# Reordering the front phase, its loads and its setup, and giving one chain's products to GpSimd, in a fused LoRA-attention and Sinkhorn-mixing kernel

## The chip, the cores and the metric

One core of one Trainium2 chip runs the whole program. The metric is the device time of one execution in microseconds, as the median of several runs. Engines are named as the profile names them: PE (TensorE), DVE (VectorE), ACT (ScalarE), POOL (GpSimd), SP (the queue that issues most DMAs).

## The reference

The input x is 128 sequences of 64 rows and 1024 channels. Two stages add to it. The first is a LoRA product followed by an attention with sigmoid weights; the second is a LoRA product followed by a mixing of four streams of 256 channels with a doubly stochastic 4x4 matrix per token.

```python
x = x + attn(lora(x, A1[id1], B1[id1]))
x = x + ffn(lora(x, A2[id2], B2[id2]))

# attn: per head of 256 channels, bq, bk, bv vectors of size 256
attn = where(causal, sigmoid(4 * (xh*bq) @ (xh*bk).T / 16), 0) @ (xh*bv)

# ffn: y is the normalised input
H_res, H_pre, H_post = y @ W_res.T + .., y @ W_pre.T + .., y @ W_post.T + ..
for _ in range(50):                     # Sinkhorn on each 4x4 matrix, in logs
    u = -logsumexp(Z + v, axis=-1); v = -logsumexp(Z + u, axis=-2)
out = mix(g, exp(Z + u + v)) @ streams + softmax(H_post) * (softmax(H_pre) . streams @ W_branch)
```

All is float32. Each sequence has its own pair of adapters (8 and 64 of rank 16).

## The kernel before, in words

Rank 16 allows everything after the first LoRA product to be done in 16 dimensions; the tables that this takes (an 8-adapter table `tab_m`, an 8x64 table `tab_c`, a 64-adapter table `tab_lg` of logits and Gram blocks, `tab_av`, and `tab_t2`) are made in a **setup** from the adapters, written to DRAM and gathered per group. The 64 pairs of sequences make 16 groups of four. Front slots 0 to 15 (one a group) run the first stage and the logits; back slots 16 to 31 run the final products and store the output. Each engine has its own hand-written program; semaphores join them, and each engine runs its list in order.

**Setup.** SP issues `load_a(0)` (16 gathers of one adapter table each, `bt`, 64 KB, L301; then two loads of x, `xt`, 1 MB each, L306), then small ones, the store of `tab_m` (L319), `load_a(1)`, `tab_av` (L322), and the halves of `tab_c` (L326) with `load_a(2)` between them. ACT's queue loads `b2_tab` (4 MB, L677), two weights, and, once x of group 0 has landed, `a2_tab` (4 MB, L685). PE runs `xb(0)`, `turn(0)`, `query(0)`, `score(0)`, then `c_table` (L438), then in slot 0 `xb(1)` and `l_table`: 32 wide products for the logits (L449), 256 small ones (32 x 32) for the Gram blocks (L458), eight transposes (L466). A float32 product stands twice in the trace, each with its own weight load.

**A front slot b.** PE: `turn2(b-1)`, `xb(b+1)` in two halves (L499, 64 products into one bank), `logit(b-1)`, `branch` (in slots 4 to 13, one or two, L478), `turn(b+1)`, `query(b+1)` (L516), `attend(b)` (L546), `score(b+1)` (L531), `cross(b)` (L556). DVE: `split(b+1)` after tick group 3 (L995, waits for both halves of `xb(b+1)`), `logits(b-1)` after group 4, `minus(b,0)` and `minus(b,1)` after groups 5 and 6 (L1006), `mask(b)` after 8 (L1016), `diag_o(b)` after 9 (L1022), `u2(b)` at the end (L1032, `turn2(b)` waits for it). ACT: `magnitude`, `power`, `logarithm` (L743, L750, L756), `weight` (L762), with `turned2(b-1)` after group 1. POOL: `spread_m`, `spread_c`, `spread_l` (L1262, L1273, L1284), its half of the mask (L1293), then three gathers for later groups (L1253). POOL's mask marks each slot in the trace.

**The chains.** The Sinkhorn iterations of four groups of slots (16 pairs each) are four chains, c = 0 to 3. Chain c starts half way through slot 4c+4 and goes on with 10.1 steps ("ticks") a slot, spread over 12 tick groups in a front slot and 8 in a back slot (`rounds`). A tick is a product of the 4x4 matrices with the scale vector uv (`k_weigh`, L1076, DVE), a sum (`k_add`, L1083, DVE), a logarithm (L778, ACT) and an exponential that makes the next uv (L782, ACT). In one turn DVE does the products of all live chains, then their sums. Chains live 10.5 slots: slots 5 to 8 have one, 9 to 12 two, 13 and 14 three, 15 two, 17 and 18 three, 19 to 22 two. uv lies in a PSUM bank (`uv_bank`) or, for chain 3 before slot 20, in SBUF.

**A back slot.** PE `final` (L636, L644) and `turn_u` (L614), ACT `turned_u` (L892), DVE 8 adds (L1234), POOL four `spread_u2` (L1352) and one `attn_rows` (L1339, L1344), SP loads and stores 5.5 MB with POOL's gather.

```python
RATE = 10.1
LAG = 4.5
A_PTS, C_PTS = 12, 8
def due(c, part):
    return min(NTICK, max(0, int(RATE * (slot - 4 * c - LAG + part / pts))))
```

Of the kernel before, what the change touches and what calls it, by code (L numbers as in the profile page):

```python
# [96 lines left out]
BORROWED = ((1, 6), (2, 7))  # L97
# [10 lines left out]
def program(nc, io):  # L108
    with ExitStack() as ctx:
# [104 lines left out]
        lgs = scr[:, 1088:1344]  # L214
# [6 lines left out]
        in_con = sem("in_con"); in_ids = sem("in_ids"); in_a1 = sem("in_a1"); in_b2 = sem("in_b2", 2)  # L221
# [16 lines left out]
        s_min = sem("s_min", 2); s_exp = sem("s_exp", 2); p_ok = sem("p_ok", 2); p_ok2 = sem("p_ok2", 2)  # L238
# [39 lines left out]
        def _(sp):  # L278
# [7 lines left out]
            sp.dma_start(a1t, io["a1t"]).then_inc(in_a1, 16)  # L286
# [31 lines left out]
            sp.wait_ge(tm_made, 1)  # L318
            sp.dma_start(tab_m, mout).then_inc(tm_out, 16)  # L319
# [84 lines left out]
        def _(pe):  # L404
# [1031 lines left out]
```

## Time and profile before

| | us |
|---|---|
| median of 3 runs (lowest, highest) | 737.65 (735.1, 740.68) |
| the profiled execution: its time | 735.53 |
| the profiled execution: its span | 733.7 |
| busy: PE, DVE, ACT, POOL | 523.4, 486.9, 326.0, 202.7 |

The span is what the rows below divide up; 1.8 us of the execution's time lie outside it. Setup takes the first 88 us, the front phase ends at about 408 us, the back phase at 733.7 us.

### The profile page before, as it was taken

The numbers are of one execution on the slowest core, as the hardware profiler recorded it, in microseconds if no ns is written. First come the engines' busy times: TensorE is split into PE (matmuls) and PEld (weight loads), VectorE is DVE, ScalarE is ACT, GpSimd is POOL, SyncE is SP. The second block draws the span as 40 slices with busy tenths as digits, with TensorE's granted clock in tenths as the row PEclk, the third lists the DMA queues.
The fourth block names the chain that finished last, engine by engine and source line by source line (L and its number), as shares of the span: only waits on it lengthen the run. The fifth ranks groups of instructions, "written<-read, shape, count | busy, mean of one in ns | idle before, by whom it ended". The sixth has DMA issues, their size and how long they took to land.

```text
span 733.7 us, 15023 instructions
## 1 busy us (share of the span) xinstructions
PE 523.4 (71%) x5260; PEld 367.1 (50%) x5260; DVE 486.9 (66%) x1218; ACT 326.0 (44%) x1120; POOL 202.7 (28%) x212
## 2 busy tenths in 40 slices
PE   4387477777667867867453394857878779989996
PEld 3266356655556645655342252434444446656553
DVE  5201022256766788888998668989989899894332
ACT  0023132435555567776676443555445545441110
POOL 0110164333322233321200352211322324435330
PEclk9989566666767677786665588675697999999998
DMA  7986636752565365563445006473678779999997
GB/s 279 364 331 225 199 92 193 261 190 105 190 224 151 124 205 186 187 207 104 162 149 224 29 31 211 158 262 141 233 255 265 266 279 340 363 385 402 405 396 288
DMA packets 92046, 166.19 MB, mean 227 GB/s; under 512 B 12405, under 2 KB 62338, under 8 KB 90882
## 3 DMA queue, kind: packets, MB, share of 16 engines
q1 hardware_dynamic: 86850, 146.70, 57.2%
q0 software_dynamic: 3840, 9.77, 4.1%
q10 hardware_dynamic: 1280, 8.75, 3.0%
q8 instruction: 42, 0.69, 0.4%
q14 instruction: 34, 0.28, 0.1%
HBM read 124.62 MB, written 44.76 MB: 231 GB/s over the span
## 4 chain that ended last, share of the span: by engine, by line
DVE 39%; issue 18%; PE 16%; SPq 7%; ACT 7%; DMA 7%; POOL 6%; DVEq 0%; POOLq 0%
DVE zone L1076 15%; DVE zone L1083 10%; DVE xt L1234 7%; PE ps L636 4%; PE ps L499 4%; ACT zone L778 3%; DMA cbuf<-tab_t 3%; ACT ps L782 3%; SPq L301 3%; PE ps L438 2%; PE ps L644 2%; SPq L362 2%; SPq L289 1%; DMA tab_m<-av 1%; POOL mbd L1262 1%
## 5 line engine op out<-in xcount | busy, mean ns | idle before, releaser
L778 ACT ACTIVATE zone<-zone 128x64 f32<-128x64 f32 x396 | 99.1, 250 | 195.9 <-DVE zone L1083 195.3
L636 PE MATMUL ps<-cbuf 128*64 128x256 f32 x1024 | 145.0, 428 | 52.3 <-ACT cbuf L892 26.2
L1076 DVE TENSOR_TENSOR zone<-zone,ps 128x256 f32<-128x256 f32 x346 | 137.4, 416 | 43.9 <-ACT ps L782 43.0
L1083 DVE TENSOR_REDUCE zone<-zone 128x64 f32<-128x256 f32 x388 | 149.0, 412 | 4.3
L636 PEld LDWEIGHTS ps<-cbuf 128*64 128x64 f32 x1024 | 75.9, 151 | 107.9 <-issue 60.0
L1234 DVE TENSOR_TENSOR xt<-xt,ps 128x512 f32<-128x512 f32 x128 | 85.2, 679 | 43.3 <-PE ps L644 41.8
L499 PE MATMUL ps<-xt,bt 128*32 128x128 f32 x2048 | 90.4, 356 | 14.1 <-issue 12.2
L1352 POOL TENSOR_TENSOR ubuf<-d_all,u_all 128x512 f32<-128x512 f32 x64 | 66.8, 1066 | 106.9 <-PE ps L614 83.5
L499 PEld LDWEIGHTS ps<-xt,bt 128*32 128x32 f32 x2048 | 81.4, 158 | 23.2 <-issue 18.4
L1293 POOL TENSOR_TENSOR prob<-prob,con 128x512 f32<-128x512 f32 x16 | 20.3, 1268 | 255.5 <-ACT prob L762 255.5
L782 ACT ACTIVATE ps<-zone 128x64 f32<-128x64 f32 x350 | 79.6, 228 | 10.9
L644 PE MATMUL ps<-av,obd 32*128 32x256 f32 x512 | 77.7, 423 | 0.0
L644 PEld LDWEIGHTS ps<-av,obd 32*128 32x128 f32 x512 | 46.5, 196 | 31.6 <-issue 27.8
L892 ACT ACTIVATE cbuf<-ps 128x512 f32<-128x512 f32 x64 | 36.5, 584 | 53.9 <-PE ps L614 53.9
L546 PE MATMUL ps<-prob,bn 128*32 128x256 f32 x128 | 14.3, 525 | 61.7 <-issue 22.2
L995 DVE TENSOR_TENSOR btc<-ps,con 128x128 f32<-128x128 f32 x16 | 4.6, 286 | 79.8 <-PE ps L499 79.7
L478 PE MATMUL ps<-ubuf,cbuf 128*128 128x256 f32 x128 | 35.6, 428 | 15.4 <-ACT av L724 15.4
L614 PE MATMUL ps<-con,ubuf 128*128 128x128 f32 x256 | 41.2, 312 | 3.2 <-POOL ubuf L1352 3.2
L1339 POOL TENSOR_TENSOR obd<-o_all,con 128x512 f32<-128x512 f32 x16 | 17.0, 1060 | 91.6 <-PE ps L644 84.3
L614 PEld LDWEIGHTS ps<-con,ubuf 128*128 128x128 f32 x256 | 32.1, 158 | 15.4 <-issue 14.8
L478 PEld LDWEIGHTS ps<-ubuf,cbuf 128*128 128x128 f32 x128 | 26.5, 216 | 19.9 <-ACT av L724 16.2
L546 PEld LDWEIGHTS ps<-prob,bn 128*32 128x32 f32 x128 | 3.3, 123 | 65.7 <-issue 47.2
(128 smaller groups left out, 643.9 us busy)
## 6 DMA issues: line engine op xcount, KB each, us to landing
xt<-in_x SPq DMA_DIRECT2D x32, 1024.0 KB, 7.3
xt<-in_xrow SPq DMA_DIRECT2D x32, 1024.0 KB, 7.9
out<-xt SPq DMA_DIRECT2D x32, 1024.0 KB, 6.0
bt<-in_bx SPq DMA_DIRECT2D x256, 64.0 KB
cbuf<-tab_t SPq DMA_DIRECT2D x128, 128.0 KB, 3.7
zone<-in_b2g ACTq DMA_DIRECT2D x2, 2048.0 KB, 10.1
cbuf<-in_a2c ACTq DMA_DIRECT2D x4, 1024.0 KB, 10.8
tab_t<-av SPq DMA_DIRECT2D x8, 512.0 KB
```

What stands on the lines that cost most here:

```text
L478: mm = pe.matmul(ps[:, 3, (j - j0) * HD:(j - j0 + 1) * HD], a2_tab[:, c * D + g * P:c * D + (g + 1) * P], wbr[:, k * HD:(k + 1) * HD], sta ...
L499: mm = pe.matmul(ps[32 * j:32 * j + 32, 0, w * P:(w + 1) * P], bt[:, u, w, 32 * j:32 * j + 32, c], xt[:, u, j, c * P:(c + 1) * P], start=( ...
L614: mm = pe.transpose(ps[:, j % 2, h * P:(h + 1) * P], ubuf[:, j % 2, h * P:(h + 1) * P], ident)
L636: pe.matmul(ps[64 * q:64 * q + 64, 4 + j, h * HD:(h + 1) * HD], ut[:, u, j, n * P + 64 * q:n * P + 64 * q + 64], t2[:, u, 2 * j + q, :], s ...
L644: mm = pe.matmul(ps[:, 4 + j, h * HD:(h + 1) * HD], obd[rows, u, n * P:(n + 1) * P], av[rows, u, n * HD:(n + 1) * HD], start=False, stop=T ...
L778: act.activation((lrow if row else lcol)[c], small[c], ACT.Ln).then_inc(k_ln[c], 1)
L782: act.activation(uv_at(c, n), (lrow if row else lcol)[c], ACT.Exp, scale=-1.0).then_inc(k_uv[c], 1)
L892: act.activation(ut[:, u, j, :], ps[:, b, :], ACT.Copy).then_inc(ut_ok[b], 1)
L1076: dve.tensor_tensor(t4(c), (kr if row else kc)[c] .rearrange("p (t i j) -> p t i j", i=4, j=4), bc(uv_at(c, n - 1).rearrange("p (t j) -> p ...
L1083: dve.tensor_reduce(s4(c), t4(c), AX, ALU.add).then_inc(k_sum[c], 1)
L1234: dve.tensor_tensor(v, v, ps[:, 4 + j, :], ALU.add).then_inc(f_ok[j], 1)
L1352: pool.tensor_tensor(ubuf[:, b, :].rearrange("p (k r j) -> p k r j", r=R, j=H), bc(d_all[:, pair, :].rearrange("p (k j) -> p k j", j=H), 2 ...
```

## The change

**Setup.** x is loaded ahead of `bt` in every `load_a`, `a1t` after `load_a(0)`; ACT waits for x of group 0 before `b2_tab` and no more before `a2_tab`. The store of `tab_m` goes from SP to POOL. `c_table` comes before `turn(0)`, `query(0)`, `score(0)` on PE, and before `front_tail(0)` on ACT. The Gram blocks are 128 products of 64 x 64 in place of 256 of 32 x 32. **Front slots.** The first half of `xb(b+1)` runs before `turn2(b-1)`; `branch` comes before `logit`; `split(b+1)` comes after `minus(b,1)`, `logits(b-1)` after tick group 7, ACT's `turned2(b-1)` after group 3. SP's stores of the branch table wait for a slot one later. **POOL.** In slots 12 to 19 POOL makes the products of the youngest chain (chain 2, then 3); uv of chain 2 lies in SBUF until slot 16; POOL's other work is put between its ticks; `spread_u2` is called a slot ahead.

```diff
+def on_pool(slot, c, m):
+    return (12 <= slot < 20 and c == slot // 4 - 1
+            and (4 <= m <= 52 or 55 <= m < 103))
 def uv_bank(slot, c):
     if slot < NGRP:
-        return (1, 6, 7, None)[c]
+        return (1, 6, None, None)[c]
...
             def load_a(g):
+                for k in range(2):
+                    n = 4 * g + 2 * k
+                    sp.dma_start(xt[:, u, 2 * k:2 * k + 2, :],
...
                 for w, tab in enumerate((io["bx"][0:NA2], io["bx"][NA1:NA1 + NA2])):
...
-                for k in range(2):
-                    n = 4 * g + 2 * k
...
             load_a(0)
+            sp.dma_start(a1t, io["a1t"]).then_inc(in_at, 16)
...
-            sp.wait_ge(tm_made, 1)
-            sp.dma_start(tab_m, mout).then_inc(tm_out, 16)
             load_a(1)
...
-                for d in range(doubles(g - 2), doubles(g - 1)):
...
+                if g >= 3:
+                    store_branch(g - 3)
...
-                        for k in range(4):
-                            a = a2_tab[:, c * D + (4 * i + k) * 2 * R:c * D + (4 * i + k + 1) * 2 * R]
+                        for k in range(2):
+                            a = a2_tab[:, c * D + (2 * i + k) * 4 * R:c * D + (2 * i + k + 1) * 4 * R]
...
                     else:
                         pe.wait_ge(bind_c, 1)
-                        pe.wait_ge(avt_made, 2)
...
             act.wait_ge(in_con, 64)
-            act.wait_ge(in_a1, 32)
+            act.wait_ge(in_a1, 16)
+            act.wait_ge(x_in[0], 16)
+            act.wait_ge(x_in[1], 16)
             for half in range(2):
                 act.dma_start(b2_tab[:, 4096 * half:4096 * half + 4096],
...
-            act.wait_ge(x_in[0], 16)
-            act.wait_ge(x_in[1], 16)
             for k in range(4):
                 act.dma_start(a2_tab[:, 2048 * k:2048 * k + 2048],
...
                 elif 4 <= m < 52:
...
-                    k_weigh(c, m - 3, (m - 4) % 2 == 1)
+                    if not on_pool(slot, c, m):
+                        k_weigh(c, m - 3, (m - 4) % 2 == 1)
...
             for b in range(NGRP):
-                for n in range(4):
+                for n in range(6):
                     ticks(b, n, A_PTS)
-                if b + 1 < NGRP:
-                    split(b + 1)
-                ticks(b, 4, A_PTS)
-                if b:
-                    logits(b - 1)
-                ticks(b, 5, A_PTS)
                 minus(b, 0)
                 ticks(b, 6, A_PTS)
                 minus(b, 1)
+                if b + 1 < NGRP:
+                    split(b + 1)
                 ticks(b, 7, A_PTS)
...
+            def k_weigh(c, n, row):
+                if n == 1:
+                    pool.wait_ge(k_a[c], 4)
+                pool.wait_ge(k_uv[c], n)
+                pool.tensor_tensor(st[c].rearrange("p (t i j) -> p t i j", i=4, j=4),
+                                   (kr if row else kc)[c]
+                                   .rearrange("p (t i j) -> p t i j", i=4, j=4),
+                                   bc(uv[c].rearrange("p (t j) -> p t j", j=4), 2,
+                                      [P, CP, 4, 4]), ALU.mult).then_inc(k_w[c], 1)
...
+            pool.wait_ge(tm_made, 1)
+            pool.dma_start(tab_m, mout).then_inc(tm_out, 16)
             pool.wait_ge(idx_ok, 2)
...
             for g in range(NGRP):
-                if g % 4 == 0:
-                    pool.wait_ge(d_ok[g // 4], 2)
-                for j in range(4):
-                    spread_u2(g, j)
-                if g + 1 < NGRP:
-                    attn_rows(g + 1)
+                for n in range(C_PTS):
+                    if g + 1 < NGRP:
...
+                        if n in (0, 1, 4, 5):
+                            spread_u2(g + 1, (0, 1, 4, 5).index(n))
+                        if n == 7 and g + 2 < NGRP:
+                            attn_rows(g + 2)
+                    ticks(NGRP + g, n, C_PTS)
```

On PE, from the end of the first setup products into slot 0, the order before was (L499 `xb`, L509 `turn`, L516 `query`, L531 `score`, L438 `c_table`, L449 and L458 `l_table`):

```order
L422 MATMUL ps<-o_all 128x128 x8
L499 MATMUL ps<-xt,bt 32x128 x64
L509 MATMUL ps<-con,btc 128x128
L516 MATMUL ps<-btc,mbd 128x64 x4
L531 MATMUL ps<-qt,btc 128x256 x4
L438 MATMUL ps<-zone,o_all 128x256 x32
L499 MATMUL ps<-xt,bt 32x128 x64
L449 MATMUL ps<-cbuf,ubuf 24x256 x32
L458 MATMUL ps<-cbuf 32x32 x256
```

and now it is (the same operations have lines some ten higher):

```order
L432 MATMUL ps<-o_all 128x128 x8
L509 MATMUL ps<-xt,bt 32x128 x64
L448 MATMUL ps<-zone,o_all 128x256 x32
L519 MATMUL ps<-con,btc 128x128
L526 MATMUL ps<-btc,mbd 128x64 x4
L541 MATMUL ps<-qt,btc 128x256 x4
L509 MATMUL ps<-xt,bt 32x128 x64
L460 MATMUL ps<-cbuf,ubuf 24x256 x32
L469 MATMUL ps<-cbuf 64x64 x128
```

`c_table` moved ahead of the three that need the gathered `tab_m`, and the Gram products are half as many. On DVE, one slot without ticks stood like this (L995 and L1000 `split`, L1040 to L1048 `logits`, L1006 `minus`):

```order
L995 TENSOR_TENSOR btc<-ps,con 128x128
L995 TENSOR_TENSOR xb<-ps,con 128x128
L1000 TENSOR_TENSOR btc<-btc 128x64
L1040 COPY lg_all<-ps 128x96
L1045 TENSOR_TENSOR gy<-ps,u_all 128x64
L1048 TENSOR_REDUCE ms_all<-gy 128x4
L1006 SCALAR_TENSOR_TENSOR prob<-ps,soft 128x512 x2
L1016 TENSOR_TENSOR prob<-prob,con 128x512
```

and now:

```order
L1017 SCALAR_TENSOR_TENSOR prob<-ps,soft 128x512 x2
L1006 TENSOR_TENSOR btc<-ps,con 128x128
L1006 TENSOR_TENSOR xb<-ps,con 128x128
L1011 TENSOR_TENSOR btc<-btc 128x64
L1051 COPY lg_all<-ps 128x96
L1056 TENSOR_TENSOR gy<-ps,u_all 128x64
L1059 TENSOR_REDUCE ms_all<-gy 128x4
L1027 TENSOR_TENSOR prob<-prob,con 128x512
```

`minus` moved ahead of `split`. On POOL, from the mask of slot 13 to that of slot 14, nothing but the spreads and two gathers stood before; now the products of chain 2 (L1313) lie between them:

```order
L1305 TENSOR_TENSOR prob<-prob,con 128x512
L1313 TENSOR_TENSOR zone<-zone 128x256 x2
L1265 DMA c_g<-tab_c,idx 128x64
L1313 TENSOR_TENSOR zone<-zone 128x256
L1265 DMA lg_g<-tab_lg,idx 128x40
L1313 TENSOR_TENSOR zone<-zone 128x256 x2
L1274 TENSOR_TENSOR mbd<-m_g,con 128x512
L1313 TENSOR_TENSOR zone<-zone 128x256 x3
L1285 TENSOR_TENSOR cbd<-c_g,con 128x256
L1313 TENSOR_TENSOR zone<-zone 128x256
L1296 TENSOR_TENSOR lbd<-lg_g,con 128x160
L1313 TENSOR_TENSOR zone<-zone 128x256 x2
```

Eleven products lie there, each behind what stands above it; over slots 12 to 19 there are 62 on POOL, and 62 fewer on DVE.

## Rows read from the trace of the kernel before

**Rows 1.** Windows: length, busy PE, PEld, DVE, ACT, POOL, clock, DMA share, GB/s.

```profile
13.00:50.00 37.00, 21.29 (x190) 17.68 (x190) 4.57 (x11) 2.47 (x7) 5.16 (x5) 0.91 1.01 379
...
105.60:121.90 16.30, 12.56 (x166) 10.01 (x166) 4.71 (x12) 5.37 (x13) 6.45 (x8) 0.69 0.60 198
...
194.70:214.60 19.90, 13.38 (x174) 11.19 (x174) 12.82 (x33) 10.39 (x34) 6.47 (x8) 0.73 0.94 312
...
355.70:384.70 29.00, 16.22 (x172) 11.88 (x170) 27.02 (x74) 19.58 (x74) 5.42 (x7) 0.68 0.48 157
...
440.70:474.90 34.20, 21.66 (x112) 11.98 (x112) 30.40 (x76) 16.03 (x64) 7.70 (x8) 0.70 0.51 176
...
660.00:733.00 73.00, 64.25 (x520) 39.77 (x518) 26.39 (x43) 8.68 (x16) 22.60 (x22) 0.98 0.97 376
```

**Rows 2.** Timeline of the setup: start, us, engine, line, operation, [idle before <-releaser].

```profile
5.64 12.47 SPq L301 DMA_DIRECT2D bt<-in_bx  x16
...
18.16 1.19 SPq L306 DMA_DIRECT2D xt<-in_x  x2
...
29.61 5.41 PE L499 MATMUL ps<-xt,bt 128*32 128x128 f32 x128 [11.24 <-issue]
...
39.34 1.37 PE L516 MATMUL ps<-btc,mbd 128*128 128x64 f32 x8 [3.39 <-POOL mbd L1262]
...
42.35 16.26 PE L438 MATMUL ps<-zone,o_all 128*128 128x256 f32 x64
```

**Rows 3.** Timeline of PE in the table of logits, and what follows on POOL.

```profile
62.09 3.64 PE L449 MATMUL ps<-cbuf,ubuf 128*24 128x256 f32 x64
65.54 1.69 PE L458 MATMUL ps<-cbuf 128*32 128x32 f32 x174
...
84.60 1.33 PE L458 MATMUL ps<-cbuf 128*32 128x32 f32 x82 [4.54 <-issue]
...
93.25 0.98 POOL L1253 DMA_INDIRECT lg_g<-tab_lg,idx  x1 [0.26 <-DMA tab_lg<-av]
...
105.58 1.27 POOL L1293 TENSOR_TENSOR prob<-prob,con 128x512 f32<-128x512 f32 x1 [1.58 <-ACT prob L762]
```

**Rows 4.** Timeline of slot 2, which has no ticks.

```profile
112.88 6.42 PE L499 MATMUL ps<-xt,bt 128*32 128x128 f32 x128
...
114.67 1.15 ACT L756 ACTIVATE soft<-soft 128x512 f32<-128x512 f32 x2
...
119.37 0.29 DVE L995 TENSOR_TENSOR btc<-ps,con 128x128 f32<-128x128 f32 x1 [7.02 <-PE ps L499]
...
120.46 1.28 DVE L1006 SCALAR_TENSOR_TENSOR prob<-ps,soft 128x512 f32<-128x512 f32 x2
```

**Rows 5.** DVE's waits from 153.6 to 412 us: total us, times, longest.

```profile
DVE btc L995 <- PE ps L499: 13.1, 6, 3.7
```

**Rows 6.** DVE's timeline in slot 13, three live chains.

```profile
345.69 1.08 DVE L1076 TENSOR_TENSOR zone<-zone,ps 128x256 f32<-128x256 f32 x3
346.70 1.06 DVE L1083 TENSOR_REDUCE zone<-zone 128x64 f32<-128x256 f32 x3
347.68 0.34 DVE L1165 RECIPROCAL zone<-zone 128x32 f32<-128x32 f32 x1
```

**Rows 7.** Groups by line and form: count | busy us, mean ns | idle before.

```profile
L778 ACT ACTIVATE zone<-zone 128x64 f32<-128x64 f32 x396 | 99.1, 250 | 195.9 <-DVE zone L1083 195.3
...
L1273 POOL TENSOR_TENSOR cbd<-c_g,con 128x256 f32<-128x256 f32 x16 | 9.9, 618 | 0.3 <-DMA c_g<-tab_c,idx 0.3
```

**Rows 8.** The line of the products on DVE: count, min/median/max ns, first and last start.

```profile
L1076 DVE TENSOR_TENSOR zone<-zone,ps x346: 356/415/423, 162.1 to 656.0; 128x256 f32<-128x256 f32 x173
L1076 DVE TENSOR_TENSOR zone<-zone x42: 409/418/1698, 429.5 to 538.3; 128x256 f32<-128x256 f32 x42
```

**Rows 9.** Timelines of POOL, then of DVE, at 440 us.

```profile
440.31 2.07 POOL L1352 TENSOR_TENSOR ubuf<-d_all,u_all 128x512 f32<-128x512 f32 x2
...
440.98 1.70 DVE L1076 TENSOR_TENSOR zone<-zone 128x256 f32<-128x256 f32 x1
```

More of the change, by code:

```diff
@@ L96 @@
 PLACE = uv_places()
-BORROWED = ((1, 6), (2, 7))
+BORROWED = ((1, 6),)
 def last_in(c, bank):
@@ L576, in _ @@
             xb(0, 1)
+            c_table()
             turn(0)
@@ L579, in _ @@
             score(0)
-            c_table()
             for b in range(NGRP):
@@ L583, in _ @@
                 more = f < NGRP
+                if more:
+                    xb(f, 0)
                 if b:
@@ L856, in _ @@
                 ticks(b, 3, A_PTS)
+                if b:
+                    turned2(b - 1)
                 power(b, 1)
@@ L1133, in tick_first @@
                 elif 55 <= m < 103:
-                    k_weigh(c, m - 4, (m - 55) % 2 == 1)
+                    if not on_pool(slot, c, m):
+                        k_weigh(c, m - 4, (m - 55) % 2 == 1)
                 elif m == 103:
@@ L1215, in _ @@
                 minus(b, 1)
+                if b + 1 < NGRP:
+                    split(b + 1)
                 ticks(b, 7, A_PTS)
-                if b == 0:
+                if b:
+                    logits(b - 1)
+                else:
                     gates()
@@ L1294, in mask, with ticks @@
                                    ).then_inc(p_ok[u], 1)
+            def k_weigh(c, n, row):
[7 more added lines that the diff above has]
+                                      [P, CP, 4, 4]), ALU.mult).then_inc(k_w[c], 1)
+            def ticks(slot, k, pts):
+                for turn in rounds(slot, k, pts):
+                    for c, m in turn:
+                        if on_pool(slot, c, m):
+                            if m < 52:
+                                k_weigh(c, m - 3, (m - 4) % 2 == 1)
+                            elif m == 52:
+                                k_weigh(c, HALF - 1, False)
+                            else:
+                                k_weigh(c, m - 4, (m - 55) % 2 == 1)
+            pool.wait_ge(tm_made, 1)
+            pool.dma_start(tab_m, mout).then_inc(tm_out, 16)
             pool.wait_ge(idx_ok, 2)
@@ L1317, in _ @@
                 else:
+                    ticks(b, 0, A_PTS)
                     if b + 1 < NGRP:
                         spread_m(b + 1)
+                    for n in (1, 2, 3):
+                        ticks(b, n, A_PTS)
                     spread_c(b)
+                    ticks(b, 4, A_PTS)
                     spread_l(b)
+                    for n in (5, 6):
+                        ticks(b, n, A_PTS)
                     mask(b)
+                ticks(b, 7, A_PTS)
                 if b + 3 < NGRP:
```

83 lines of the change are left out of this document (49 added, 34 removed).

## The prediction

> **What bounds the kernel now.** I read the busy times by stretch first, then the timeline of one slot of each kind, then the waits. No engine bounds the whole. In the setup the DMA engines do: from 13 to 50 us they are busy throughout at 379 GB/s [rows 1], that is 0.379 MB/us. In slot 2 nothing is full: PE is busy 12.56 of 16.3 us and DVE 4.71 [rows 1], so a ring of waits sets the time. With one chain DVE is busy 12.82 of 19.9 us [rows 1]. With three chains DVE is the bound, 27.02 of 29.0 us and 30.40 of 34.2 [rows 1]. At the end DMA is again: share 0.97 at 376 GB/s [rows 1]. That last stretch moves the same bytes after the change, so I take it to start earlier and not to shrink.
>
> The sum is made against the profiled execution, 735.53 us; the median of the runs shown is 2.1 us above it, and I add that at the end.
>
> **Setup.** Before, `bt` is issued first, 16 gathers in 12.47 us from 5.64, and x at 18.16; `xb(0)` starts at 29.61 after 11.24 us of idling [rows 2], since over 4 MB from ACT's queue came in between. Now x goes out at about 5 us; 2 MB and what is ahead of it take some 7 us, so x lands near 13, and ACT's `b2_tab` starts only then. `bt` is still issued one by one, until about 19, and lands near 21. So `xb(0)` starts at 21, and ends 5.4 us later. `c_table` follows at once: 26.4 + 16.3 = 42.7. Before, it started at 42.35, behind `query(0)`, for which PE had idled 3.39 us until `tab_m` was gathered and spread [rows 2]. That gather is now covered by `c_table`; if the cover fails, 3.4 us come back. Then `query` and `score`, some 3 us, and `xb(1)`, at most the 5.4 of the first: 51.
>
> `l_table` also needs `a2_tab`, queued behind `b2_tab`: with the two weights 8.35 MB from 13 us on, while SP brings about 5.6 MB (rest of `bt`, `a1t`, group 1, `tab_av`, half of `tab_c`). 14 MB at 0.379 MB/us take 37 us; with a start that is not full, 53. So PE waits a little here, and `l_table` starts at 53 where it started at 62.09 [rows 3]: -9. Its Gram part lasts from 65.54 to 85.93, in bursts with holes; 4.54 us before the last, in which PE waits for nothing that the trace shows [rows 3]. I read the holes as the arrival of PE's instructions, so half the instructions leave half the holes: 20.4 x 0.5 = -10.2. The sum is -19; I take -17, as SP's issues for group 3 and their bytes lie ahead of the small stores of the logits table. Its landing, 93.25, is what counts: POOL's chain from there to mask 1 at 105.58 (12.3 us, of which 1.58 were a wait for ACT [rows 3]) is unchanged. Bounds: -6, where the bytes are the floor, and -25, where nothing waits for `a2_tab` and the holes shrink with the traffic.
>
> Of the 512 products the first burst has 174 and the last 82 [rows 3], so the two between have 128 each, with as many weight loads. The Trainium skill, "Runtime: NRT & Kernel Launch", section "Instruction fetch mechanics", has instructions come in blocks of 256, fetched while the block before runs, at a cost that is mostly hidden. The trace bears out the count and not the hiding. By the rule the holes would be something else, and need not go with the count; that is the second rival.
>
> **Slots 2 to 4.** In slot 2 ACT has ended `logarithm` at 115.82, but DVE begins `minus` at 120.46, as `split` stands ahead of it and waits 7.02 us for `xb` [rows 4]. Two rings pass here. Through `minus`, `mask`, `attend`, `cross`, `u2`, `turn2` and `xb`: now 4.6 us shorter. Through `xb` (6.42 us [rows 4]), `split`, `turn`, `query`, `attend`, `cross`: half of `xb`, 3.2 us, now lies beside `u2` and `turn2`. The smaller gain counts, 3.2, less some 0.7, as ACT's `turned2` now stands between the two `power`s and waits for that half: 2.5 in each of three slots, -7.5 (bounds -3 and -10).
>
> **Slots 5 to 12.** Here DVE's wait for `xb` at `split` is 13.1 us in six waits [rows 5]. In its new place `xb` has ended: it starts at `cross` and lasts some 6 us, while DVE works off six tick groups, 7 us and more. Nothing takes the place of the wait but the ticks, which wait for ACT alone. I take all of it, -13; some 0.6 us of each wait is ACT's share of a tick and stays, but then `split` itself fits in it. Bounds -5 and -16. SP's stores a slot later and x ahead of `bt` I cost at nothing, as these loads are hidden behind two slots; without that cover the slots could not fall under the some 15 us that SP's issues for a group take.
>
> **Three chains.** 62 products leave DVE. Three in a row take 1.08 us, started 0.33 apart, and with the sums a turn takes 1.99 [rows 6]. So a product is worth 0.33 us of DVE's time, not its 0.415 [rows 8]. On POOL the nearest operation, 128x256 with two inputs from SBUF, takes 0.618 [rows 7]. The youngest chain's turn is then: sum 0.42, logarithm 0.25 and exponential as much [rows 7], POOL 0.62, and four hops, 1.75 to 1.8; DVE's own is 1.99 - 0.33 = 1.66. So a turn alone costs 1.8, and the other DVE work of a slot hides the rest. Slots 13, 14 and 18, ten products each: -3.4, -3.4, -3. Slot 17: -4, as blocked products go too (one took 1.70 us beside POOL's `spread_u2` [rows 9]). Slots 15 and 19 have two live chains, whose turn is about 1.8 as it is: -1 and -0.5. On POOL, which is in order, gathers, spreads and `attn_rows` stand ahead of products; DVE's turn covers them but at a slot's end, about 0.5 us, which is in these figures; without the cover see the upper bound. Sum -15. Bounds: +10, if each of the some 20 such operations in slots 13, 14, 17 and 18 holds DVE for 0.5 us and the turn gains nothing, and -24 (62 x 0.33 and the blocked ones). I take -15, nearest to DVE's own rows.
>
> Of DVE's products those that read uv from PSUM never took over 423 ns in 346, whatever POOL did; those with both inputs in SBUF took up to 1698 [rows 8], beside POOL [rows 9]. The products left on DVE in slots 13, 14, 17 and 18 are of the first kind. A rule bears on this and speaks against giving POOL work: the Trainium skill, "SBUF — State Buffer", section "Who interferes with whom", has a DVE instruction with two SBUF inputs and a GpSimd one that reads SBUF shut each other out, and spares a DVE instruction with one SBUF input. The trace agrees, 1.70 us; as a price for all products it is the fifth rival.
>
> **Sum.** -17 - 7.5 - 13 - 15 = -52.5: 735.5 becomes 683, and the median, with 2.1, **685 us**.
>
> **Rivals**, each against the median of 737.65.
> First, the setup is held by bytes: `a2_tab` lands last, and what PE saves it waits. For it: the DMA engines full from 13 to 50 us [rows 1]; against: `c_table` and `xb(1)` cover most of that loading. Setup -6 in place of -17: 696.
> Second, the holes do not go with the count. Then only half the bursts go: 20.4 less two holes of 4.5 and a third like them leaves 6.9; half is 3.5 in place of 10.2. Setup -10: 692.
> Third, POOL's chain sets the turn in slots 13 to 19. For it: a turn of 1.8 with guessed hops, and ACT serves the youngest chain last; against: 1.99 now [rows 6]. The term is then 0 to +3: 702. That the change does not do what it says, that POOL takes products and DVE only waits in their place, is this rival.
> Fourth, the good ends together: setup -23, POOL's term -20: 674.
> Fifth, slower: POOL's products and DVE's operations shut each other out throughout. A blocked product cost 1.28 us over its 0.42 [rows 8, 9]; 62 x 1.28 = +79, less the 20 saved, +59, against -37.5 from the rest: 759. It decides from 0.95 us a product on (57.5 / 62). Against it: the 346 rows that never stretched.
>
> **How the numbers follow.** Forecast (675 to 694) 0.48; rivals in order 0.13, 0.09, 0.15, 0.11, 0.04. The range 664 to 710 holds all but the fifth and the far ends of the others, some 0.15 together. A difference of 1% is about what a measurement here tells from none. Of the cases only the fifth lies above 745, and to end between 730 and 745 nearly all terms have to fail together: faster 0.93, same 0.03, slower 0.04.
>
> **What would show it.** Right: `xb(0)` near 21 us and `c_table` right behind it; half the holes in the Gram products, the logits table landed near 76; DVE's wait at `split` gone, slots 2 to 4 near 13.8 us and 5 to 8 near 16.5; slots 13 and 14 near 26, with POOL's products near 0.62 us; the last stretch still at DMA share 0.97. Wrong: `a2_tab` later than 60; DVE's sums of the youngest chain waiting for POOL by over 0.3 us a turn; products on DVE stretched beyond 0.42; slots 5 to 8 that keep 19 us because another wait took the place of `split`'s.

## The result, and the profile after

The changed kernel takes 699.17 us (median of 4 runs, 698.37 to 706.37) against 736.38 for the kernel before on the same chip: ratio 0.951, 95% interval 0.943 to 0.959. Faster, by 37 us where 52.5 were forecast; the profiled executions differ by 37.1 us (735.53 and 698.44, spans 733.7 and 696.6).

I lay the two traces side by side by one mark, the start of VectorE's copy into `u2_all` (`u2`, the last work of a slot of the front); the last mark is the first store of `out`, at three quarters of slot 16. Gains are cumulative.

```
end of               before   after    gain   in this stretch   forecast
setup and slot 1     112.14  102.79     9.4              -9.4        -17
slots 2 to 4         163.63  145.06    18.6              -9.2       -7.5
slots 5 to 8         246.05  219.14    26.9              -8.3  } -13
slots 9 to 12        339.61  313.39    26.2              +0.7  }
slots 13 to 15       415.78  384.69    31.1              -4.9  }
to the first store   440.73  412.10    28.6              +2.5  } -15
the rest             733.7   696.6     37.1              -8.5  }
```

Windows of the changed kernel (length, busy PE, PEld, DVE, ACT, POOL, clock, DMA share, GB/s): the setup, slots 2, 3, 7 and 14, a stretch of the second half with three chains, and the end.

```profile
13.00:50.00 37.00, 27.07 (x229) 22.94 (x228) 5.64 (x13) 10.13 (x26) 5.78 (x6) 0.90 1.00 371
102.79:115.49 12.70, 10.82 (x178) 8.28 (x174) 5.01 (x13) 5.49 (x12) 5.89 (x8) 0.82 0.44 157
115.49:126.39 10.90, 8.57 (x178) 6.69 (x172) 5.01 (x14) 5.49 (x12) 6.18 (x8) 1.00 0.93 274
178.29:196.15 17.86, 13.01 (x166) 9.66 (x162) 12.14 (x33) 10.84 (x35) 7.92 (x10) 0.81 0.79 239
339.71:364.04 24.33, 11.00 (x102) 7.71 (x102) 22.61 (x66) 17.69 (x70) 9.23 (x14) 0.64 0.76 263
412.10:443.68 31.58, 18.46 (x106) 10.23 (x108) 26.36 (x69) 16.04 (x64) 9.12 (x12) 0.81 0.52 183
622.00:695.00 73.00, 65.94 (x534) 40.74 (x530) 27.37 (x45) 8.68 (x16) 22.59 (x22) 1.00 0.99 381
```

Against [rows 1] VectorE's share with three chains fell little (22.61 of 24.33; 26.36 of 31.58), and the last 73 us move bytes at nearly the rate of before (381 GB/s, 376 there).

The setup, PE's timeline (start, us, operation, idle before):

```profile
24.10 6.05 PE L509 MATMUL ps<-xt,bt 128*32 128x128 f32 x128 [5.75 <-DMA bt<-in_bx]
30.08 14.08 PE L448 MATMUL ps<-zone,o_all 128*128 128x256 f32 x64
...
51.33 6.08 PE L509 MATMUL ps<-xt,bt 128*32 128x128 f32 x128 [5.04 <-DMA bt<-in_bx]
57.24 3.63 PE L460 MATMUL ps<-cbuf,ubuf 128*24 128x256 f32 x64
60.80 8.01 PE L469 MATMUL ps<-cbuf 128*64 128x64 f32 x256
...
90.88 0.87 PE L581 MATMUL ps<-lbd,b2t 128*128 128x160 f32 x2 [4.45 <-POOL lbd L1296]
```

`xb(0)` comes 5.5 us earlier than in [rows 2] (8.6 forecast) and `c_table` right behind it; the Gram products have no hole at all and last 8.0 us. But `logit(0)` waits for its table. Why is in the timelines of SyncE's queue and of POOL:

```profile
19.23 29.08 SPq L310 DMA_DIRECT2D bt<-in_bx  x16
...
67.03 0.94 SPq L305 DMA_DIRECT2D xt<-in_x  x2
68.16 9.87 SPq L310 DMA_DIRECT2D bt<-in_bx  x16
78.08 0.43 SPq L335 DMA_DIRECT2D tab_lg<-av  x1
```

```profile
84.50 0.97 POOL L1265 DMA_INDIRECT lg_g<-tab_lg,idx  x1 [5.80 <-DMA tab_lg<-av]
...
90.28 0.45 POOL L1296 TENSOR_TENSOR lbd<-lg_g,con 128x160 f32<-128x160 f32 x1 [3.55 <-DMA lg_g<-tab_lg,idx]
```

TensorE had ended the table's products at 68.8 us, and SyncE went on issuing group 3's loads until 78.0 (e3, which stores the table first, issues that store at 69.4). POOL's fetch, at 93.25 before [rows 3], is at 84.50 where I had 76.

VectorE's waits from 131 to 377 us, the stretch that answers to [rows 5] (total us, times, longest):

```profile
DVE zone L1087 <- ACT ps L792: 23.8, 49, 1.2
DVE zone L1094 <- POOL zone L1313: 6.0, 10, 1.3
DVE obd L1033 <- PE ps L555: 6.0, 6, 2.4
...
DVE btc L1006 <- PE ps L509: 0.8, 1, 0.8
```

The wait at `split` is gone, 13.1 us to 0.8; a wait for `attend` of 6.0 us stands in the list. POOL's products, and the sums and products of VectorE, by group (count | busy us, mean ns | idle before) and, for the last, by line (min/median/max ns):

```profile
L1094 DVE TENSOR_REDUCE zone<-zone 128x64 f32<-128x256 f32 x388 | 151.7, 415 | 24.3 <-POOL zone L1313 18.5 <-ACT zone L798 0.6
...
L1313 POOL TENSOR_TENSOR zone<-zone 128x256 f32<-128x256 f32 x62 | 39.9, 643 | 90.8 <-ACT zone L792 90.1
```

```profile
L1087 DVE TENSOR_TENSOR zone<-zone,ps x314: 361/420/424, 143.6 to 619.0; 128x256 f32<-128x256 f32 x157
L1087 DVE TENSOR_TENSOR zone<-zone x12: 418/422/1104, 385.1 to 500.8; 128x256 f32<-128x256 f32 x12
```

A product on POOL takes 0.643 us (0.62 forecast), and VectorE waits 18.5 us for them in 22 waits, 18.5 / 62 = 0.30 us a product on average.

### The profile page after: what moved, and what is told of

It is laid out like the page before. It is cut to its first block, busy times and chain, and to the rows that moved or that the text cites. A ratio compares the mean times of both kernels' runs of the same rounds, so it can differ in the third digit from the quotient of the medians.

```text
span 696.6 us, 14500 instructions
## 1 busy us (share of the span) xinstructions
PE 504.5 (72%) x5004; PEld 349.1 (50%) x5004; DVE 462.6 (66%) x1156; ACT 327.5 (47%) x1120; POOL 241.1 (35%) x275
## 3 DMA queue, kind: packets, MB, share of 16 engines
q10 hardware_dynamic: 1280, 8.75, 3.1%
## 4 chain that ended last, share of the span: by engine, by line
DVE 41%; PE 16%; SPq 13%; ACT 12%; issue 8%; POOL 5%; DMA 4%; DVEq 0%; POOLq 0%; ACTq 0%
DVE zone L1087 14%; DVE zone L1094 11%; SPq L310 7%; DVE xt L1246 7%; ACT zone L788 5%; PE ps L646 4%; ACT ps L792 4%; DMA cbuf<-tab_t 3%; POOL zone L1313 2%; PE ps L654 2%; SPq L372 2%; DVE prob L1017 2%; PE ps L565 2%; PE ps L489 2%; PE ps L555 2%
## 5 line engine op out<-in xcount | busy, mean ns | idle before, releaser
L1094 DVE TENSOR_REDUCE zone<-zone 128x64 f32<-128x256 f32 x388 | 151.7, 415 | 24.3 <-POOL zone L1313 18.5
L1087 DVE TENSOR_TENSOR zone<-zone,ps 128x256 f32<-128x256 f32 x314 | 126.4, 417 | 46.3 <-ACT ps L792 45.7
L1246 DVE TENSOR_TENSOR xt<-xt,ps 128x512 f32<-128x512 f32 x128 | 85.3, 680 | 44.4 <-PE ps L654 42.4
L509 PE MATMUL ps<-xt,bt 128*32 128x128 f32 x2048 | 79.3, 319 | 12.0 <-DMA bt<-in_bx 10.8
L509 PEld LDWEIGHTS ps<-xt,bt 128*32 128x32 f32 x2048 | 67.9, 149 | 19.1 <-DMA bt<-in_bx 11.5
L792 ACT ACTIVATE ps<-zone 128x64 f32<-128x64 f32 x318 | 72.4, 228 | 10.0
L1313 POOL TENSOR_TENSOR zone<-zone 128x256 f32<-128x256 f32 x62 | 39.9, 643 | 90.8 <-ACT zone L792 90.1
L654 PEld LDWEIGHTS ps<-av,obd 32*128 32x128 f32 x512 | 45.6, 192 | 30.8 <-issue 27.3
L624 PE MATMUL ps<-con,ubuf 128*128 128x128 f32 x256 | 41.6, 308 | 13.1 <-POOL ubuf L1400 13.1
L1017 DVE SCALAR_TENSOR_TENSOR prob<-ps,soft 128x512 f32<-128x512 f32 x32 | 21.4, 683 | 34.1 <-ACT soft L766 34.1
L489 PE MATMUL ps<-ubuf,cbuf 128*128 128x256 f32 x128 | 41.2, 478 | 0.0
L519 PE MATMUL ps<-con,btc 128*128 128x128 f32 x16 | 6.1, 382 | 39.6 <-DVE xb L1006 39.6
L565 PE MATMUL ps<-cbd,obd 128*128 128x64 f32 x128 | 24.2, 352 | 12.3 <-DVE obd L1033 5.2
```

What stands on the lines that cost most here:

```text
L489: mm = pe.matmul(ps[:, 3, (j - j0) * HD:(j - j0 + 1) * HD], a2_tab[:, c * D + g * P:c * D + (g + 1) * P], wbr[:, k * HD:(k + 1) * HD], sta ...
L509: mm = pe.matmul(ps[32 * j:32 * j + 32, 0, w * P:(w + 1) * P], bt[:, u, w, 32 * j:32 * j + 32, c], xt[:, u, j, c * P:(c + 1) * P], start=( ...
L624: mm = pe.transpose(ps[:, j % 2, h * P:(h + 1) * P], ubuf[:, j % 2, h * P:(h + 1) * P], ident)
L654: mm = pe.matmul(ps[:, 4 + j, h * HD:(h + 1) * HD], obd[rows, u, n * P:(n + 1) * P], av[rows, u, n * HD:(n + 1) * HD], start=False, stop=T ...
L792: act.activation(uv_at(c, n), (lrow if row else lcol)[c], ACT.Exp, scale=-1.0).then_inc(k_uv[c], 1)
L1087: dve.tensor_tensor(t4(c), (kr if row else kc)[c] .rearrange("p (t i j) -> p t i j", i=4, j=4), bc(uv_at(c, n - 1).rearrange("p (t j) -> p ...
```

## Experiments

All times stand against the changed kernel's 699 us, spans against its 696.6. The first four ran on one chip, the next four on a second, the last four on a third, each beside the kernel before; the ratio is to that one.

**e1: POOL's products back on VectorE.**

```
 def on_pool(slot, c, m):
-    return (12 <= slot < 20 and ...
+    return False
-        return (1, 6, None, None)[c]
+        return (1, 6, 7, None)[c]
...
-BORROWED = ((1, 6),)
+BORROWED = ((1, 6), (2, 7))
```

> Changed kernel with the products of slots 12 to 19 back on VectorE (chain 2 writes to bank 7 again); all else as changed. Theory A (the prediction's term, as the slot marks of the changed kernel now read it): GpSimd's products are worth about 11 us, in slots 13, 14, 17, 18 and the neighbours 15 and 19, so this run reads 699 + 11 = 710 us (707 to 714). Theory B (the products moved were in VectorE's shadow, and slots 13 to 19 got shorter because logits and split come at other places): 699 to 702 us. Theory C (GpSimd's products stretch VectorE's own work and cost what they give): 690 to 698 us.

Measured: 715.96 us, ratio 0.974 (0.967 to 0.981). By the marks it is 2.2 us behind the changed kernel at the end of slot 12 (1.9 at the end of slot 11, before POOL's first product), and from there loses 1.7 in slot 13, 2.1 in 14, 0.2 in 15, nothing to the first store, then 2.8, 3.0 and 3.1 from each second store to the next: 12.9 us. Another 1.2 come behind the chains. So theory A, with a time 2 us above its range; the products are worth 12.9, not 15.

**e2: `logits(b-1)` ahead of tick group 7 where a chain starts.**

```
+                if b and b % 4 == 0:
+                    logits(b - 1)
                 ticks(b, 7, A_PTS)
-                if b:
+                if b % 4:
                     logits(b - 1)
```

> Changed kernel, with logits(b-1) ahead of tick group 7 in slots 4, 8 and 12 alone, where a new chain starts and ScalarE's first tick of it waits in group 7 for the sum that logits leaves. Theory A (that wait holds ScalarE, and with it weight(b,1), and eats the gain forecast for slots 5 to 12): the slots 4, 8, 12 or the ones behind them are 1 to 3 us shorter each, 699 - 6 = 693 us (690 to 696). Theory B (the wait is short or lies beside other waits, and slots 5 to 12 are held by something else): 697 to 700 us, and the wait of ScalarE for the sum goes into a wait of VectorE for TensorE's logits.

Measured: 701.86 us, ratio 0.955 (0.948 to 0.963). Slots 4, 8 and 12 last 18.3, 23.1 and 27.5 us, in e1, which has `logits` behind group 7 as in the changed kernel, 18.4, 23.0 and 27.4. Moving `logits` gains nothing there: theory B, though the time lies 2 us above its range too.

**e3: the table of logits stored ahead of group 3's loads.**

```
-            load_a(3)
             sp.wait_ge(tl_ev2, 4)
...
                                  [:, s]).then_inc(tg_out, 16)
+            load_a(3)
```

> Changed kernel, with SyncE's two stores of the logits table ahead of load_a(3) instead of behind it. Theory A (the table left late because SyncE was still issuing load_a(3) until 78.0 us, 8 us after the table lay ready): the gather lands at about 76 instead of 84.5 us and the end of slot 1 comes 6 to 8 us earlier: 699 - 7 = 692 us (690 to 694). Theory B (the cross terms' table, whose gather lands at 78 us, or the bytes under way bound slot 1 as well): the end of slot 1 moves by 0 to 3 us: 696 to 699 us. Theory C (load_a(3) is late for slot 2): what slot 1 gains, slot 2 loses: 698 to 700 us.

Measured: 689.73 us, ratio 0.941 (0.933 to 0.948). Slot 1 ends at 94.67 us, 8.1 earlier, and the 8.1 stay to the end (8.5 at the first store). Theory A, 0.3 us below its range. PE, POOL and SyncE's queue now:

```profile
83.45 0.54 PE L581 MATMUL ps<-lbd,b2t 128*128 128x160 f32 x2
```

```profile
75.11 0.98 POOL L1265 DMA_INDIRECT lg_g<-tab_lg,idx  x1 [0.18 <-issue]
```

```profile
69.44 0.38 SPq L334 DMA_DIRECT2D tab_lg<-av  x1
69.86 3.90 SPq L341 DMA_DIRECT2D tab_lg<-av  x8
```

The fetch goes out at 75.1, the 76 of the prediction, without a wait for the table, and `logit(0)` no longer waits.

**e4: Gram products of 32 columns again**, 512 of PE's matrix products and weight loads more than the changed kernel's 512.

```
-                        for k in range(2):
-                            a = a2_tab[:, c * D + (2 * i + k) * 4 * R:...]
+                        for k in range(4):
+                            a = a2_tab[:, c * D + (4 * i + k) * 2 * R:...]
```

> Changed kernel with the Gram products of 32 columns again (512 instructions of TensorE in the place of 256). Theory A (the holes between bursts of instructions in the kernel before come with the number of instructions): two to four holes of 3 to 5 us come back in the Gram products, they end 10 to 18 us later, mask of slot 1 moves by 6 to 14 us: 705 to 713 us. Theory B (the holes came from the loads that were under way at that time, and those are now over when the products start): no hole, the products end 2 to 8 us later, hidden in part behind load_a(3) on SyncE: 699 to 702 us.

Measured: 703.89 us, ratio 0.958 (0.951 to 0.965). PE's timeline:

```profile
60.11 0.62 PE L469 MATMUL ps<-cbuf 128*32 128x32 f32 x46
62.31 1.30 PE L469 MATMUL ps<-cbuf 128*32 128x32 f32 x128 [1.58 <-issue]
66.04 1.93 PE L469 MATMUL ps<-cbuf 128*32 128x32 f32 x128 [2.43 <-issue]
73.06 1.94 PE L469 MATMUL ps<-cbuf 128*32 128x32 f32 x128 [5.08 <-issue]
77.06 1.39 PE L469 MATMUL ps<-cbuf 128*32 128x32 f32 x82 [2.07 <-issue]
```

The holes are back, four of them, 11.2 us, at every 128th product, and the products end at 78.4 us instead of 68.8. That is theory A for the holes; the time lies between the two ranges. What ends the holes stands in the DMA part of the pages, e4's first, then the changed kernel's (queue and kind of its packets, their number, MB, share of the DMA engines' time):

```profile
q8 instruction: 42, 0.69, 0.4%
```

```profile
q8 instruction: 40, 0.66, 0.4%
```

These packets hold 16 KB each. The page of the kernel before has 42 too, for 10520 matrix products and weight loads of PE, 41 times 256; the changed kernel has 10008, 39 times 256. In e4 four of them start at 59.8, 63.5, 70.2 and 74.6 us, and the four blocks behind the holes begin 2.5 to 2.8 us later; in the kernel before they start at 69.5, 75.8 and 82.2, and the blocks behind its holes begin 2.4 to 2.7 later. So PE waited for its instructions.

Yet slot 1 ends only 1.4 us later: in the changed kernel that table waited until 78.0 on SyncE anyway, and here it is stored from 80.1. The gain in the Gram products was real and was not paid out. (In slot 3 it loses 2.2 us more by the clock, of which below.)

**e5: `split(b+1)` back at its old place on VectorE**, behind tick group 3, all else as changed.

```
+                if b + 1 < NGRP and n == 4:
+                    split(b + 1)
...
                 minus(b, 1)
-                if b + 1 < NGRP:
-                    split(b + 1)
```

> Changed kernel, with split(b+1) back at its old place on VectorE (behind tick group 3, ahead of both minus). Theory A (the prediction's: the wait that split had there is what its move took away): VectorE waits for xb at split again, slots 2 to 4 come out 1 to 3 us longer each, slots 5 to 8 some 2 us each, slots 9 to 12 hardly (they had 2.0 us of that wait before): 699 + 14 = 713 us (708 to 718). Theory B (the earlier xb, whose first half now goes beside u2, had already cut the wait, and the move itself gave little): 699 to 704 us. Theory C (a late split makes TensorE's turn, query and attend late, and this costs more than it gives where a slot has two branches): slots 9 to 12 come out shorter by 0.5 to 2 us each, and the whole 695 to 706 us.

Measured: 704.25 us (700.4 to 706.43), ratio 0.959 (0.954 to 0.963). The profiled execution is the fastest of the four; its span, 698.6, is only 2.0 over the changed kernel's, and the 2.1 us that it is behind at the end of slot 3 runs without this edit show as well (2.0 in e6, 2.1 in e10). The slots tell the theories apart (us):

```
                 before   e5 (split early)   changed (split late)
slots 5 to 8      82.42              78.68                  74.08
slots 9 to 12     93.56              90.04                  94.25
```

Both A and C, each in its slots: the late `split` gives 4.6 us in slots 5 to 8 and takes 4.2 in 9 to 12, net 0.4 in these two traces. (The other runs with the late `split` and the same order in these slots have 73.6 to 74.9 and 93.7 to 95.0.) VectorE's waits here, from 127 to 315 us:

```profile
DVE btc L1006 <- PE ps L509: 11.2, 5, 5.5
...
DVE obd L1033 <- PE ps L555: 2.1, 5, 0.5
```

The old wait is back in five slots. Of its 11.2 us, 5.5 stand in slot 4, ahead of the stretch of [rows 5], and 5.7 in slots 5 to 8; the 13.1 of [rows 5] were 11.1 in slots 5 to 8 and 2.0 in 9 and 10. So the other edits had taken more than half of that wait already, which is a part of theory B. Most of the wait for `attend` is gone. In slot 11 PE shows what the late place does. First the changed kernel, then e5:

```profile
277.52 0.47 PE L519 MATMUL ps<-con,btc 128*128 128x128 f32 x1 [4.74 <-DVE xb L1006]
277.78 1.83 PE L526 MATMUL ps<-btc,mbd 128*128 128x64 f32 x8
279.41 3.00 PE L489 MATMUL ps<-ubuf,cbuf 128*128 128x256 f32 x8
282.34 0.64 PE L555 MATMUL ps<-prob,bn 128*32 128x256 f32 x8
```

```profile
275.41 0.27 PE L519 MATMUL ps<-con,btc 128*128 128x128 f32 x1
275.52 1.00 PE L526 MATMUL ps<-btc,mbd 128*128 128x64 f32 x8
279.09 3.67 PE L489 MATMUL ps<-ubuf,cbuf 128*128 128x256 f32 x8 [2.57 <-ACT av L734]
283.29 0.64 PE L555 MATMUL ps<-prob,bn 128*32 128x256 f32 x8 [0.53 <-DVE prob L1027]
```

With the late place PE idles 4.74 us for `split`, then `turn`, `query` and the second `branch` go back to back into `attend`, and VectorE waits (1.4, 2.4 and 0.8 us in slots 9 to 11). With the early one `turn` and `query` lie in that hole.

**e6: POOL's products in slots 13, 14, 17 and 18 alone.**

```
-    return (12 <= slot < 20 and c == slot // 4 - 1
+    return (slot in (13, 14, 17, 18) and c == slot // 4 - 1
```

> Changed kernel, with GpSimd's products in slots 13, 14, 17 and 18 alone; those of slots 12, 15, 16 and 19, which have three chains in part or two, are back on VectorE. Run e1 gives GpSimd's products 12.9 us in all: 1.7 and 2.1 in slots 13 and 14, 2.8, 3.0 and 3.1 in slots 16 to 18, and nothing in 12, 15 and 19. Theory A (a slot keeps its own gain): 699 + 3 = 702 us (700 to 704), with slot 16 alone longer. Theory B (with two chains the product is as cheap on VectorE, and slot 15 or 19 gains by the shorter hop): 696 to 699 us.

Measured: 702.85 us, ratio 0.955 (0.950 to 0.959). It is 2.0 us behind at the end of slot 12 (by the start, slot 3 above all) and 2.6 at 517 us, when the products are over: those of the other slots give 0.6 us. The spans differ by 5.1; the last 2.5 come behind the products, at a granted clock of 0.96 against 0.99. The 3 us that I expected slot 16 to lose rested on my reading the steps between stores a slot too early; the first two belong to slots 17 and 18, and the third lies mostly in 19.

**e9: e3, and `attn_rows(1)` behind the fourth `spread_u2`.**

```
-            attn_rows(1)
             spread_u2(0, 2)
             spread_u2(0, 3)
+            attn_rows(1)
```

> Kernel of run e3 (table of logits stored ahead of load_a(3)), and at the start of the second half GpSimd's attn_rows(1) behind the fourth spread_u2 instead of ahead of the third. In the changed kernel slot 16 takes 27.4 us from the last u2 to the first store, before it took 25.0. Theory A (TensorE's turn_u waits for the third spread_u2, which stands 2.2 us behind attn_rows(1) on GpSimd): slot 16 is 2 us shorter, 689.7 - 2 = 687.7 us (686 to 689). Theory B (that slot is bound by VectorE's chains): 689 to 691 us.

Measured: 686.69 us (684.46 to 687.91), ratio 0.933 (0.929 to 0.938), the lowest median of all. From the last `u2` to the first store it takes 23.85 us, where e3 takes 27.37 and the changed kernel 27.41: 3.5 us, more than A's 2, and past the kernel before (24.95). POOL and PE in the changed kernel, then PE in e9:

```profile
387.60 2.07 POOL L1400 TENSOR_TENSOR ubuf<-d_all,u_all 128x512 f32<-128x512 f32 x2
389.62 1.04 POOL L1387 TENSOR_TENSOR obd<-o_all,con 128x512 f32<-128x512 f32 x1
390.82 0.97 POOL L1392 DMA_INDIRECT av<-tab_av,idx  x1 [0.16 <-issue]
391.82 2.07 POOL L1400 TENSOR_TENSOR ubuf<-d_all,u_all 128x512 f32<-128x512 f32 x2
```

```profile
392.93 2.12 PE L624 MATMUL ps<-con,ubuf 128*128 128x128 f32 x8 [1.55 <-POOL ubuf L1400]
```

```profile
384.52 1.59 PE L624 MATMUL ps<-con,ubuf 128*128 128x128 f32 x8
```

**e10: TensorE's second `branch` behind `cross(b)`.**

```
-                if BRANCH[b] == 2:
-                    branch(doubles(b) + 1)
                 attend(b)
...
                 cross(b)
+                if BRANCH[b] == 2:
+                    branch(doubles(b) + 1)
```

> Changed kernel, with TensorE's second branch of slots 8 to 13 behind cross(b) instead of ahead of attend(b). Theory A (in these slots VectorE's wait for attend took the place of its wait for xb, 4.6 us in slots 9 to 11, since the late split pushes turn, query and the second branch ahead of attend): that wait goes down to under 0.5 us, and slots 8 to 13 lose 0.5 to 2 us each: 699 - 6 = 693 us (690 to 696). Theory B (the wait is beside waits of the ticks on ScalarE, so two chains set these slots whatever attend does): 698 to 700 us, VectorE waiting for ScalarE in place of attend.

Measured: 717.36 us, ratio 0.975 (0.971 to 0.980): 18 us slower, which neither theory had. Slots 9 to 12 last 24.7, 26.6, 26.0 and 31.2 us. The waits of slot 11:

```profile
DVE zone L1087 <- ACT ps L792: 5.8, 7, 3.5
...
ACT av L734 <- PE ps L489: 4.9, 1, 4.9
```

ScalarE copies that branch out ahead of tick group 11, so it now stands 4.9 us in front of the ticks, and VectorE behind it. The experiment put a new wait on ScalarE, and says nothing on what it was made for.

**e11: e9, with two gathers ahead of `mask(0)` on POOL and `spread_m(2)` ahead of the table of logits.**

```
-                    mask(0)
                     pool.wait_ge(tc_out, 32)
                     fetch(c_g, tab_c, 0, 1, c_in)
                     fetch(c_g, tab_c, 1, 1, c_in)
+                    mask(0)
                     spread_c(0)
+                    spread_m(2)
...
-                    if b + 1 < NGRP:
+                    if 1 < b < NGRP - 1:
                         spread_m(b + 1)
```

> Kernel of run e9, with GpSimd's order in slots 0 and 1 changed: the two gathers of the cross terms' table ahead of mask(0) and not behind it, and spread_m(2) in slot 0 behind spread_c(0) instead of behind the gathers at the start of slot 1. In e3 cross(0) waited 0.95 us for the first, query(2) 2.0 us for the second. Theory A (GpSimd's order sets slots 0 and 1 now that the table of logits comes in time): slots 0 and 1 together 2 to 3 us shorter, 686.7 - 2.5 = 684 us (683 to 685.5). Theory B (the table of logits, whose gathers stand behind, moves back by what is moved ahead): 686 to 688 us.

Measured: 688.80 us, ratio 0.936 (0.931 to 0.941), above both ranges. Slot 1 ends at 93.09 us, 1.6 earlier than in e9; slots 2 and 3 give 2.3 back (13.4 and 13.5 us against 12.7 and 12.0), at a granted clock of 0.75 in both against 0.85 and 0.84. A in part, lost again in slots of a lower clock.

**e12: e9, with `a2_tab` loaded behind group 1's gathers.**

```
+            act.wait_ge(b_in[1], 256)
             for k in range(4):
                 act.dma_start(a2_tab...
```

> Kernel of run e9, with ScalarE's load of a2_tab held until group 1's gathers have landed. SyncE's sixteen gathers for group 1 took 29 us to issue in the changed kernel (24 in e9), beside 8.4 MB from ScalarE, and xb(1) waited 5.0 us for them. Theory A (order of the bytes matters): the gathers are issued in 10 to 14 us, xb(1) follows score(0) without a wait, and slot 0 ends 2 to 5 us earlier: 686.7 - 3 = 683.5 us. Theory B (the sum of the bytes holds the setup, the prediction's first rival): a2_tab comes later by what group 1 comes earlier, TensorE waits for it ahead of l_table, and slot 0 ends at the same time or up to 8 us later: 686 to 695 us.

Measured: 700.51 us, ratio 0.951 (0.946 to 0.956), above both ranges. SyncE's queue and PE:

```profile
23.04 16.15 SPq L310 DMA_DIRECT2D bt<-in_bx  x16
```

```profile
44.99 13.40 PE L448 MATMUL ps<-zone,o_all 128*128 128x256 f32 x48 [8.97 <-ACT cst L704]
```

The gathers go out in 16 us instead of 24, but the wait stands in ScalarE's order ahead of `c_table`'s copies, and PE loses 9 us there. Slot 0 ends 10.6 us later, nearly all for that reason and not for the bytes. Whether the bytes bound the setup stays open.

**e13: e9, with `split` early in slots 10, 11 and 12 alone.**

```
+                early = b in (10, 11, 12)
                 for n in range(6):
+                    if early and n == 4:
+                        split(b + 1)
...
-                if b + 1 < NGRP:
+                if b + 1 < NGRP and not early:
                     split(b + 1)
```

> Kernel of run e9, with split(b+1) back at its old place in slots 10, 11 and 12 alone. Run e5 gave 2.0, 1.9 and 0.7 us less in these with the old place, and 1.1 to 1.5 more in each of slots 6 to 8. Theory A (the two effects belong to their slots, and the late split costs where a second branch stands between query and attend): slots 10 to 12 are 4 to 5 us shorter together, 686.7 - 4.5 = 682 us (681 to 683.5). Theory B (the slots behind take back what these save): 685 to 688 us.

Measured: 687.64 us (679.62 to 690.21), ratio 0.927 (0.919 to 0.935). Slots 10 to 12 take 70.02 us, in e9 71.97: 2.0, half of A's, at a granted clock of 0.74 in slots 10 and 11 (0.85 and 0.77 in e9). The time lies in B's range, but the slots behind take nothing back: e13 is 1.3 us behind e9 ahead of slot 10 and loses 0.8 at the first store.

**e14: e9 with e11, e12 and e13.**

> Kernel of run e9 with the edits of e11, e12 and e13 together. If each gives its own part: 686.7 - 2.5 - 3 - 4.5 = 677 us (675 to 679). If the bytes hold the setup: 686.7 - 4.5 = 682 us, up to 8 us more if a2_tab comes late.

Measured: 690.75 us, ratio 0.938 (0.931 to 0.945), above both forecasts. It is 8.7 us behind e9 at the end of slot 1 for e12's reason. Slots 10 to 12 take 67.73 us, 4.2 less than in e9, here at 0.84 and 0.83. So the early `split` gives slots 10 to 12 between 2.0 and 4.2 us, 4.5 in e5. e9 and e13 cannot be told apart; both beat the changed kernel by over 10 us.

## Why the prediction was right or wrong

The sign was right, and each term has the sign forecast; 15 of 52.5 us are missing.

**Setup, -17, measured -9.4.** `xb(0)` came 3 us later than forecast: `bt` was issued by 14.6 us and not until 19, but `xb(0)` still waited for it until 24.1 (23.5 to 27.5 in the other runs). `l_table` began at 57.2 (53 forecast), and not for `a2_tab`, the wait that I had priced: the last packet of ScalarE's loads ended at 45.6. It was `xb(1)` ahead of it that waited 5.0 us for group 1's `bt`. (My sum of bytes was off as well: 8.35 counts units of 2^20 bytes, 8.75 MB in the profile's, so that 14 should read 14.6, at 0.379 MB/us 1.7 us more.) The Gram products gave more, 20.4 us down to 8.0. To the end of the products that is 17 us of 19. The failing step is the next: I wrote that SP's issues for group 3 lie ahead of the stores of the table, and took 2 us for it. They cost 8: e3 gives 8.1 back by moving them.

**The holes** were forecast to halve; they went. e4 brings them back with the count alone, so the second rival falls, and each hole there ends 2.5 to 2.8 us after a 16 KB packet of instructions starts. A block of 128 products and as many weight loads lasts 1.3 to 1.9 us with 32 columns and 8.01 / 2 = 4.0 with 64, while in e4 the blocks began 3.7, 7.0 and 4.0 us apart. So a block of 4.0 us covers the arrival of the next in the changed kernel, but only just: five other runs with 64 columns have holes of 0.2 to 1.3 us. By this the Trainium skill, "Runtime: NRT & Kernel Launch", section "Instruction fetch mechanics", which has the fetch mostly hidden behind the running block, holds for the changed kernel and not for the short products. What delays a packet's start is not shown.

**Slots 2 to 4, -7.5, measured -9.2.** The size hangs on the clock: slot 3 took 10.9 us here and in two more runs with the same order in that slot, 12.0 in three and 13.1 to 13.5 in six; with 13.3 the term is -6.8. How much each of the two rings gave is not shown. With `split` early again (e5) slots 2 to 4 take 45.9 us, against 44.4 to 45.4 in those six runs and 51.5 before; so the late `split` gives only some 1 us of it and the other edits the rest.

**Slots 5 to 12, -13, measured -7.6.** The step "nothing takes the place of the wait but the ticks" failed. The wait did go, but e5 shows that the late place of `split` is worth 4.6 us in slots 5 to 8 and costs 4.2 in 9 to 12: there VectorE's wait for `attend`, 4.6 us in slots 9 to 11 and none before, took its place. That the second `branch` causes it is argued from slot 11's timeline alone; slots 8, 12 and 13 have a second `branch` too and no wait for `attend`, and e10 did not test it. The 7.3 us that e5 still has over the kernel before in these slots come from the rest of the change, which had cut the wait for `xb` from 13.1 to 5.7 us; most likely that is TensorE's order, which I did not take apart. My other suspect, ScalarE's wait at a chain's start, fell with e2.

**Three chains, -15.** The products are worth 12.9 (e1): about 2 us each in slots 13 and 14 instead of 3.4, some 8.4 in 17 and 18, where I had 7, and 0.6 in all others (e6) instead of 1.5. VectorE's wait of 0.30 us a product is at the mark that I had set for it; that it is what slots 13 and 14 lack is not shown. The third rival, 0 to +3, falls, and so does the fifth (its price, 57.5 / 62, is 0.93 us a product and not 0.95): the products left on VectorE with one input in PSUM take at most 424 ns in a run with 62 products on POOL. That agrees with the Trainium skill, "SBUF — State Buffer", section "Who interferes with whom", where a VectorE instruction with one SBUF input is spared. Missed altogether: `attn_rows(1)`, moved ahead of two `spread_u2`. The stretch to the first store grew by 2.5 us; e9 takes off 3.5. I had priced POOL's order by VectorE's turns alone, where TensorE was waiting.

The first rival's time (696) is near the measured one, but its mechanism was not what happened: `a2_tab` was there 11.6 us before `l_table` began, and PE had the table's products done at 68.8 us.

## What to carry to other kernels

When a gain is forecast at one place, follow the data to its consumer and read every queue on the way in its order: 8 us of this setup lay behind 18 loads that nobody needed yet. Removing a wait is worth what the next arrival allows, and that differs between stretches; here the same move gave 4.6 us in slots 5 to 8 and cost 4.2 in 9 to 12, where VectorE then waited for `attend`. Before moving a wait onto an in-order engine, list what stands behind it: e10 and e12 both lost more to that than they could have won.

## What the runs showed of the hardware that was not expected

The same instructions take different times by the granted clock, from run to run. Slot 3 in the changed kernel is in the third window above; here is the same slot in e6, which has no other edit before slot 12:

```profile
115.08:128.35 13.27, 11.41 (x174) 8.92 (x170) 5.01 (x13) 5.49 (x12) 6.17 (x7) 0.76 0.93 289
```

TensorE was granted 1.00 in the one, 2.4 GHz throughout, and 0.76 in the other, a mean by which it ran about half of the slot at 1.2 GHz, with 5.01 us of VectorE and 5.49 of ScalarE in both; 2.4 us in one slot. What decides it, these runs do not show. An effect of 1 to 2 us in a slot bound by TensorE therefore needs marks in several runs. The whole program shows it too: the mean granted clock was 0.814 to 0.832 in the four runs of the changed kernel, and 0.768 to 0.796 in those of the kernel before beside the experiments. How much of the 37 us comes by the clock was not taken apart.

SyncE's sixteen gathers of a group took 8.5 us to issue before ScalarE's loads began, 29.1 beside them (24.4 in e9) and 16.2 beside half of them (e12): the cost of issuing rose with the traffic of another queue.
